# Softmax denominators of chunks 1 and 2: reciprocal in quarters on the vector engine instead of ln and exp on the scalar engine

## The edit

The test for the VectorE path starts at m = 8 (`NPAIR`) instead of m = 23, so the 15 pairs m = 8 to 22 change over. In each, ScalarE's ln at step 3 and exp at step 5 of the next pair are gone; VectorE does four reciprocals of 128 columns at steps 1, 2, 3 and 4, and the multiplication into `QO` comes at step 5 instead of step 6. m = 0 to 7 stay on ScalarE.

```diff
 def reciprocal_on_dve(m):
-    return 8 * NC - 9 <= m < 8 * NC - 1
+    return NPAIR <= m < 8 * NC - 1

 def a_recs(m):
-    return m + 1 if m < 8 * NC - 9 else 8 * NC - 8
+    return m + 1
...
         def normalize(m):
             lo = (m // NPAIR) * 4096 + (m % NPAIR) * 512
             if reciprocal_on_dve(m):
-                vector.wait_ge(v_rec, 4 * (m - (8 * NC - 9)) + 4)
+                vector.wait_ge(v_rec, 4 * (m - NPAIR) + 4)
             else:
                 vector.wait_ge(a_rec, a_recs(m))
```

## The program it belongs to

```python
xn = _layernorm(x, axis=-1)
scores = einsum('bhqd,bhkd->bhqk', q, k) * dh ** (-0.5) + bias   # q, k, v from xn @ w_qkv
attn = softmax(scores, axis=-1)
s = (einsum('bhqk,bhkd->bhqd', attn, v) -> (b, n, H * dh)) @ w_o
g = silu(xn @ weight.T + scaling * lora(xn, gate))
x = x + s * g
```

## Where the time went without the edit

| what | before |
|---|---|
| median of 3 runs | 630.28 us (629.49 to 660.84) |
| the profiled execution's own time | 627.97 us |
| its span on the slowest core | 626.4 us |
| spans of the 8 cores | 622.7 to 626.4 us |
| TensorE matmul busy | 561.1 us, 90% |
| ScalarE busy | 369.7 us, 59% |
| VectorE busy | 359.8 us, 57% |
| chain that ended last | PE 68%, DVE 13%, issue 10%, ACT 6% |

### Profiler output for the unedited kernel

The page is one execution under the profiler, slowest core; times in us unless marked ns, Lnnn a source line. Parts: engine busy times, 40 slices in busy tenths (PEclk is TensorE's granted clock), DMA queues, the critical chain, the costliest instruction groups (busy, mean ns, idle before and its releaser), DMA issues.

```text
span 626.4 us, 14705 instructions; the slowest of 8 cores (622.7 to 626.4 us)
## 1 busy us (share of the span) xinstructions
PE 561.1 (90%) x5152; PEld 263.7 (42%) x5152; DVE 359.8 (57%) x682; ACT 369.7 (59%) x460; POOL 69.0 (11%) x152
## 2 busy tenths in 40 slices
PE   1878888889999999999989999999999999997793
PEld 1534444444444444444434444444444444443241
DVE  7448689874685632263442336656564856564556
ACT  3122533336777778787868777566666766675350
POOL 3101201110112111111111110000101010101014
PEclk9988999979999999999999999999999999999898
DMA  8999502231011000007044011222222262110003
GB/s 221 174 211 186 132 31 52 51 79 41 18 35 20 18 1 2 1 3 135 1 69 71 1 36 55 72 71 79 64 77 70 80 207 101 38 37 6 0 2 136
DMA packets 27434, 42.01 MB, mean 67 GB/s; under 512 B 16722, under 2 KB 16850, under 8 KB 26852
## 3 DMA queue, kind: packets, MB, share of 16 engines
q1 hardware_dynamic: 24448, 28.84, 16.2%
q0 software_dynamic: 2016, 11.03, 10.7%
q10 hardware_dynamic: 900, 1.21, 0.6%
HBM read 40.03 MB, written 8.39 MB: 77 GB/s over the span
## 4 chain that ended last, share of the span: by engine, by line
PE 68%; DVE 13%; issue 10%; ACT 6%; DMA 2%; DVEq 1%; ACTq 0%; SPq 0%
PE psF L427 37%; PE psO L544 15%; PE psS L518 10%; ACT P L667 5%; PE psS L524 4%; DVE rot L762 2%; DVE rot L767 2%; PE psF L428 1%; DMA tgT<-tg 1%; DVE VA L741 1%; DMA QO<-x 1%; DVE wv L791 1%; DVE oc L848 1%; DVE oc L843 1%; DVE stats L724 1%
## 5 line engine op out<-in xcount | busy, mean ns | idle before, releaser
L667 ACT ACTIVATE P<-psS,biasc 128x1024 bf16<-128x1024 f32 (+1 forms) x320 | 297.9, 980 | 130.1 <-PE psS L524 65.0
L427 PE MATMUL psF<-xnT,wqk 128*64 128x512 bf16 x512 | 129.7, 396 | 7.4 <-DVE QO L763 2.6
L428 PE MATMUL psF<-xnT,wqk 128*64 128x512 bf16 x512 | 130.0, 397 | 0.0
L518 PE MATMUL psS<-QO,KT 64*128 64x512 bf16 (+3 forms) x640 | 104.2, 353 | 18.1 <-ACT P L667 16.9
L544 PE MATMUL psO<-P,VA 128*64 128x512 bf16 (+3 forms) x636 | 112.2, 351 | 1.1 <-DVE oc L842 1.1
L985 POOL TENSOR_SCALAR_AFFINE_SELECT P<-P 128x256 bf16<-128x256 bf16 x128 | 53.9, 431 | 521.3 <-ACT P L667 521.0
L544 PE MATMUL psO<-P,ones 128*64 128x512 bf16 (+3 forms) x636 | 110.2, 351 | 0.6 <-DVE oc L843 0.6
L427 PEld LDWEIGHTS psF<-xnT,wqk 128*64 128x64 bf16 x512 | 52.3, 113 | 69.0 <-issue 34.8
L427 PE MATMUL psF<-wqk,xnT 128*64 128x512 bf16 x256 | 65.3, 382 | 5.8 <-DVE wv L791 3.8
L427 PE MATMUL psF<-wv,xnT 128*64 128x512 bf16 x256 | 63.2, 388 | 4.2 <-DVE QO L763 3.1
L518 PEld LDWEIGHTS psS<-QO,KT 64*128 64x128 bf16 x640 | 28.1, 94 | 89.7 <-issue 81.4
(11 more groups left out here) (108 smaller groups left out, 666.9 us busy)
## 6 DMA issues: line engine op xcount, KB each, us to landing
wv<-x SPq DMA_DIRECT2D x12, 512.0 KB, 3.6
y<-wv SPq DMA_DIRECT2D x24, 256.0 KB, 2.0
QO<-x SPq DMA_DIRECT2D x8, 512.0 KB, 5.1
KT<-x SPq DMA_DIRECT2D x8, 512.0 KB, 5.9
wqk<-w_qk POOLq DMA_DIRECT2D x8, 512.0 KB, 20.9
wv<-w_v POOLq DMA_DIRECT2D x2, 1024.0 KB, 23.4
wqk<-w_ffT POOLq DMA_DIRECT2D x1, 2048.0 KB, 16.1
wqk<-w_o POOLq DMA_DIRECT2D x1, 2048.0 KB, 16.1
```

The source lines that it names most:

```text
L427: tensor.matmul(out[0:64, :], weights[:, 0:64], moving, start=start, stop=stop)
L428: return tensor.matmul(out[64:128, :], weights[:, 64:128], moving, start=start, stop=stop)
L518: mm = tensor.matmul(psS[:, lo + pre:lo + 512], KT[rows, kt:kt + 128], QO[rows, q + pre:q + 512], start=True, stop=not decay)
L667: scalar.activation(dst[:, :, pre:512], src[:, :, pre:512], AF.Exp, bias=biasc[:, 0:1], scale=0.125).then_inc(a_exp, 1)
```

## Expected

The prediction took TensorE, not ScalarE, to bound chunks 1 and 2. A gain of 2 us and a cost of 3.2 us summed to about +1 us, 631.5 us, with 8 chances in 10 for 627 to 636.5 us.

## Timing with the edit

Run time went up by 0.83%.

The kernel after takes 634.65 us (634.20 to 634.95, 4 runs) where the kernel before took 629.88 us in the same comparison; the ratio is 1.0083, with a 95% interval of 1.0071 to 1.0096. It is slower by about 5 us, inside the range that was given. (One run of before, at 660.84 us, was in a slower state of the chip; it counts in the median of 629.88 us, which is 629.49 us without it, and is left out of the ratio.)

What follows compares the result with a forecast made beforehand.

Steps and rivals of the forecast that it cites:

- main cause of the loss: Chunk 1, where VectorE also does rotary evictions and layer-norm statistics: added reciprocals make 21.9 us of work for 18.
- VectorE's excess: Chunk 1, 168 to 186 us: VectorE's work exceeds the time by 3.9 us, of which 3 us were taken as lost.
- 3.2 us forecast: Whole cost in chunk 1: 3 us lost at 168 to 186 us, plus a few tenths in one or two other places.
- delayed evictions of the filler's banks: Chunk 1: the 3.9 us excess delays these and the unload of the output bank; some absorbed, 3 us lost.
- unlikely tail: Excess at every rotary pair of chunk 1, TensorE's pauses lower its clock: over 2% slower, about 644 us; chance of slower 0.04.
- The gain: Mostly chunk 2: exponentials come earlier without the ln and exp, returning at most 4.7 us of TensorE's waits; 2 us taken.
- forecast +1.2 us: Whole kernel: the sum of gain and cost, -2 + 3.2, which the prediction rounds to about +1 us, 631.5 us.

## Afterwards

### Why the prediction was right, and where its terms were off

The prediction: TensorE bounds chunks 1 and 2, so the 21.6 us taken from ScalarE bring back little, and the 56 us given to VectorE cost only where it is full already, in chunk 1; 2 us gained, 3.2 us lost, 631.5 us in all with a range of 627 to 636.5. Measured were 634.65 us, a ratio of 1.0083 (1.0071 to 1.0096). The kernel works through four chunks of 512 queries (0 to 3), each as eight pairs of heads; the length of a pair below is the time from one unload of the output bank by VectorE to the next. Pairs 1 to 4 of chunk 1 took 47.97 us before and 52.32 after.

- **The main cause of the loss was forecast and is shown: VectorE's work no longer fitted where it was already full.** In pair 2 of chunk 1, VectorE's work rose from 9.24 to 12.51 us and the pair from 10.31 to 13.02 us. Halving the length of the reciprocals of three pairs, with the layer-norm statistics placed ahead of them, took 1.60 us of work off VectorE there and made the pair shorter by 1.60 us. Taking the statistics out of the pair instead, with all reciprocals kept, brought it to 10.64 us (the kernel as a whole became slower, 639.95 us, since they then held ScalarE up in four later pairs). Leaving only the first three pairs that changed over on ScalarE brought the kernel back to the time before, 628.35 us, ratio 1.0002 (0.9990 to 1.0015).
- **The size of VectorE's excess was about right, its path was not.** The 3.2 us forecast stand against 3.3 us, which is what pairs 1 to 4 still lost with the statistics placed ahead of the reciprocals. The prediction named delayed evictions of the filler's banks first; TensorE waited for none of them between 145 and 250 us, before or after. What grew there was its wait for the unload of the output bank, from 1.1 to 2.2 us, and to 3.8 us with the statistics first.
- **A step was missing.** The reciprocals stand ahead of the layer-norm statistics on VectorE, and ScalarE takes its logarithm of the variance ahead of the next exponential. ScalarE waited 6.7 us there instead of 0.3, and TensorE 2.3 us in one go. Putting the statistics first removed this, with the chunk's pairs 1 to 4 shorter by 1.1 us on five cores, and by 2.7 us on the three whose granted clock had dropped to half after that wait. Since the slowest core counts, those three matter. The prediction had the clock only in its unlikely tail, at about 644 us, as what would come of an excess in every rotary pair of the chunk. The same statistics placed first in the kernel before changed nothing (ratio 1.0005, 0.9989 to 1.0021).
- **The gain was put too high.** The term was 2 us; chunk 2 became 0.7 us shorter. TensorE's waits for the exponentials in chunk 2, 4.7 us in nine places before, were 4.0 us in six after, so most of those waits had nothing to do with the ln and exp.
- **A remainder.** One pair of chunk 3, with the same program, became 0.59 us longer on every core after the change. TensorE's waits in it grew by as much: for one eviction (L791) from 0.5 to 0.9 us, for the exponentials from 0.6 to 0.8 us (core 0). The pair kept its length when only the last twelve of the fifteen pairs were moved, and grew by 0.21 us when only the first three were. Why the waits grew stays open.

From the last unload of chunk 0 to the last of all, five cores became 4.2 to 4.7 us longer and the three with the lowered clock 5.8 to 6.2 us; the 5 us measured on the slowest core lie between. That is four times the forecast +1.2 us. The gain that came out too small, the missing step and the remainder all point the same way, and the time lies in the range because the range was wide enough, not because the sum was close; that part was luck.

### What to carry to other kernels

Moving work from one engine to another that is idle on average costs what it overfills locally. Cut the trace at a recurring event (here the unload) and compare, stretch by stretch, the receiving engine's busy time plus the new work with the stretch's length: three pairs with room (5 to 7 of chunk 1) took 3.4 us each for nothing, and pair 2, without room, became 2.71 us longer for 3.27. Where the sum fits, look at what part of the stretch the new instructions fall in: pair 1 had room for its 3.2 us as a whole, but the last of the four reciprocals fell in 6.01 us that were already 5.80 us full, and the pair grew by 0.77 us. Then look at what already waits for the receiving engine: an instruction put ahead of a small result that another in-order engine needs can pass its length on to everything behind that wait (here 1.1 us, and 2.7 us where the granted clock fell after it).

### What the hardware showed that was not expected

- The VectorE reciprocal costs by its columns: 128 columns took 0.94 us, 64 took 0.49 us, so about 7.0 ns a column beyond a small fixed part; a copy of 512 columns from the output bank took 0.68 us, 1.3 ns a column. The Trainium skill, "VectorE: DVE Perf Modes", section "First, the fixed hardware budget", says the reciprocal is an iterative divide with a repeat count of 8; that it costs more a column than a copy agrees with the trace, where the ratio of the two is about 5.
- The same wait of 2.3 us of TensorE was followed by a granted clock of 0.50 on three cores, while it stayed at 1.00 on five, in one execution of one program. The lower clock made pairs 2 and 3 of chunk 1 longer by 1.6 us.
- From the last unload of chunk 0 on, the lengths of most pairs agree to about 0.03 us between the cores and, for the same program, between runs, while the eight spans of one execution spread by 3.6 to 9.0 us; in the kernel before only 0.07 us of that spread arose between there and the last unload. Among the exceptions are the pairs around a lowered clock and one pair of chunk 3, which on core 0 alone took 34.53 us instead of 31.02 when only the last twelve of the fifteen pairs were moved.
